# A 5x5 convolution as matmuls: tiles of 4 by 8 pixels in three blocks of 128 rows, weights built by two engines

### What does this kernel compute?

```python
# _L1_conv: DIM 8, HEADS 32, TOTAL 128; x (8, 128, 64, 64) after a norm over channels
qkv = conv1x1(x, w_qkv)                              # 384 channels
# depthwise 5x5 (w_dw: 384 x 1 x 5 x 5), padding 2, then grouped 1x1 (w_pw: 384 x 4, groups of 4 channels)
agg = grouped1x1(depthwise5x5(qkv, w_dw), w_pw)
out = relu_linear_att(concat(qkv, agg))              # 32 heads of 8 channels: relu(q) (relu(k)^T [v, 1])
x = x + batchnorm(conv1x1(out, w_proj))
```

### What does the change do?

The tile becomes 4 by 8 pixels (128 tiles) and the group 4 channels, so a row block is again 128 rows, but three blocks (views) of 128 rows reach the whole stencil: two of them are `patches` read at two row offsets, and the third, `by_columns`, holds the left and right edges, copied from `patches` in pieces of 32 partitions. The 48 steps g stay, each with two groups of 4 channels. For each step the weights are two 128x384 matrices: GpSimd builds one, and the second is built by ScalarE in four operations of 128x96, but every fourth one by GpSimd. TensorE runs two times three products of 128 columns. The taps differ per group of 4, so they take 128 x 32 x 96 words for each of q, k and v in turn, in one buffer that is refilled in four slices of 8 groups for keys and again for values, on the queue of the other loads. Patches, the stored result and the loads between them have runs of 128 words instead of 256. At the end of the first layer three edge copies are VectorE's and one is ScalarE's. The order of tokens in the whole kernel follows the tiles; in the first layer this splits products of 512 columns in two of 256, and loads of row statistics in twice as many.

```diff
-VIEWS, WEIGHTS = 4, 4
-
-BORDERED = HB * HB + HB
+QC, VIEWS, WEIGHTS = 4, 3, 4
+GROUPS4, POSITIONS = C // QC, 32
+ROWS_T, COLS_T = SIDE // 4, SIDE // 8
+TILED = ROWS_T * COLS_T
+
+BORDERED = TILED + COLS_T
+SLICES = 4
...
+                            for b in range(2):
+                                last = to_channels(bank(0), 0, c, b, start=True, stop=True)
+                            last.then_inc(own["step_pe"], 1)
...
+def patches_of(d, patches, j, q, e, at=slice(0, GROUPS4)):
+
+    a, first = q // 2, (q % 2 * 2 + e) * 32 + q // 2 * 16
+    src = d["qkv"][0:1, j, 2 * q + e, :, :].rearrange("a (g c) (f n) -> (a c f) g n", c=QC, f=4)[:, at, :]
+    return patches[j % 2][first:first + 16, at, a * COLS_T:a * COLS_T + TILED], src
+
+
+def move_edge(patch, edge, side, v, at=slice(0, GROUPS4)):
+
+    grid = lambda t: t.rearrange("p g (r w) -> p g r w", w=COLS_T)
+    of, to = 0 if side else 96, side * 64 + v * 32
+    src = grid(patch[of:of + 32, at, v * COLS_T:v * COLS_T + TILED])
+    dst = grid(edge[to:to + 32, at, :])
+    left, right = slice(0, COLS_T - 1), slice(1, COLS_T)
+    return (dst[:, :, :, left], src[:, :, :, right]) if side else (dst[:, :, :, right], src[:, :, :, left])
...
+                for side, v in ((1, 0), (1, 1), (0, 0)):
+                    move(side, v)
...
+    by_pool = lambda g: g % 4 == 3
...
+        weight = [sb(f"weight{k}", [128, 2, VIEWS, 128]) for k in range(WEIGHTS)]
+
+        view = [[patches[k][:, :, v * COLS_T:v * COLS_T + TILED] for k in range(2)] for v in range(2)] + [by_columns]
...
+        def wait_for_taps(engine, g):
+            if g >= PER_J and g % PER_SLICE == 0:
+                engine.wait_ge(taps_loaded[g // PER_J, g % PER_J // PER_SLICE], 16)
+            if g >= WEIGHTS:
+                engine.wait_ge(group_pe, g - WEIGHTS + 1)
...
+                def load_taps(j, n):
+
+                    sp.wait_ge(group_pe, (j - 1) * PER_J + (n + 1) * PER_SLICE)
+                    at = slice(n * 2 * PER_SLICE, (n + 1) * 2 * PER_SLICE)
+                    sp.dma_start(dw[:, at, :], d["dw"][:, j * GROUPS4:(j + 1) * GROUPS4, :][:, at, :]).then_inc(taps_loaded[j, n], 16)
+
+                def load_x(p):
+                    at = slice(p * 2 * CH, (p + 1) * 2 * CH)
+                    sp.dma_start(kept["X"][:, at], d["x2"][0, :, at]).then_inc(x_loaded, 16)
...
                 for dst, name in large:
                     sp.dma_start(dst, d[name]).then_inc(weights_loaded, 16)
-                for p in range(QUADS):
-                    at = slice(p * 2 * CH, (p + 1) * 2 * CH)
-                    sp.dma_start(kept["X"][:, at], d["x2"][0, :, at]).then_inc(x_loaded, 16)
+                load_taps(1, 0)
+                load_x(0)
+                load_x(1)
+                load_taps(1, 1)
+                load(4)
+                load_x(2)
+                load_taps(1, 2)
+                load_x(3)
                 for q in range(QUADS):
-                    src = d["qkv"][0:1, 0, q, :, :].rearrange("a c (f n) -> (a c) f n", f=PH)
-                    sp.dma_start(kept["queries"][q][:, :].rearrange("c (f n) -> c f n", f=PH), src).then_inc(own_loaded, 16)
-                for half in loaded:
-                    load(half)
+                    src = d["qkv"][0, 0, 2 * q:2 * q + 2, :, :].rearrange("e c n -> c e n")
+                    sp.dma_start(kept["queries"][q][:, :].rearrange("c (e n) -> c e n", e=2), src).then_inc(own_loaded, 16)
+                load_taps(1, 3)
+                load(5)
 
                 sp.wait_ge(read_done, PER_J)
                 for h in range(QUADS):
-                    dst = d["agg"][0:1, :, :, h * N:(h + 1) * N].rearrange("a (g c) f n -> (a c f) g n", c=GC)
-                    sp.dma_start(dst, out[on(h), :, :]).then_inc(stored, 16)
+                    dst = d["agg"][0:1].rearrange("a (g c) f n -> (a c f) g n", c=QC)[on(h)]
+                    sp.dma_start(dst, out[on(h), :, :].rearrange("p g (i n) -> p (g i) n", i=2)).then_inc(stored, 16)
+                for n in range(SLICES):
+                    load_taps(2, n)
...
-                    if g >= WEIGHTS:
-                        pool.wait_ge(group_pe, g - WEIGHTS + 1)
-                    shape = [128, VIEWS * QUADS, GC, PH]
-                    taps = dw[:, g, :].rearrange("p (t f) -> p t f", f=PH).unsqueeze(2).broadcast_to(shape)
-                    mix = pw[:, g, :].unsqueeze(1).unsqueeze(3).broadcast_to(shape)
-                    nc.gpsimd.tensor_tensor(weight[g % WEIGHTS][:, :, :].rearrange("p t (q c f) -> p (t q) c f", c=GC, f=PH), taps, mix, ALU.mult).then_inc(weight_done, 1)
+                    wait_for_taps(pool, g)
+                    for i in range(2 if by_pool(g) else 1):
+                        n = 2 * g + i
+                        shape = [128, VIEWS, QC, POSITIONS]
+                        taps = dw[:, n % GROUPS4, :].rearrange("p (v t) -> p v t", v=VIEWS).unsqueeze(2).broadcast_to(shape)
+                        mix = pw[:, g, i * QC:(i + 1) * QC].unsqueeze(1).unsqueeze(3).broadcast_to(shape)
+                        nc.gpsimd.tensor_tensor(weight[g % WEIGHTS][:, i, :, :].rearrange("p v (c t) -> p v c t", c=QC), taps, mix, ALU.mult).then_inc(weight_pool, 1)
...
-                    pe.wait_ge(weight_done, g + 1)
+                    pe.wait_ge(weight_pool, built_by_pool(g))
+                    pe.wait_ge(weight_act, built_by_act(g))
...
-                    if j == 0:
+                    for i in range(2):
+                        at, n = slice(i * TILED, (i + 1) * TILED), 2 * (g % PER_J) + i
                         for v in range(VIEWS):
-                            last = nc.tensor.matmul(ps[:, g % BANKS, 0:N], weight[g % WEIGHTS][:, v, :], view[v][0][:, g, :], start=(v == 0), stop=(v == VIEWS - 1))
-                    else:
-                        for k in range(2):
-                            on_patches = slice(k * 128, (k + 1) * 128)
-                            for v in range(VIEWS):
-                                last = nc.tensor.matmul(ps[:, g % BANKS, on_patches], view[v][j % 2][:, g % PER_J, on_patches], weight[g % WEIGHTS][:, v, :],
-                                                        start=(v == 0), stop=(v == VIEWS - 1))
+                            pair = weight[g % WEIGHTS][:, i, v, :], view[v][j % 2][:, n, :]
+                            last = nc.tensor.matmul(ps[:, g % BANKS, at], *(pair if j == 0 else pair[::-1]), start=(v == 0), stop=(v == VIEWS - 1))
...
+                def weights(g):
+                    wait_for_taps(act, g)
+                    if by_pool(g):
+                        return
+                    for c in range(QC):
+                        last = nc.scalar.activation(weight[g % WEIGHTS][:, 1, :, c * POSITIONS:(c + 1) * POSITIONS], dw[:, (2 * g + 1) % GROUPS4, :].rearrange("p (v t) -> p v t", v=VIEWS),
+                                                    ACT.Copy, scale=pw[:, g, QC + c:QC + c + 1])
+                    last.then_inc(weight_act, 1)
+
+                for g in range(WEIGHTS):
+                    weights(g)
...
-                        to = (keys if j == 1 else values)[:, :, at:at + GC].rearrange("p (q f) c -> p q f c", f=PH)
-                        nc.scalar.activation(to, ps[:, g % BANKS, 0:N].rearrange("p (q c f) -> p q f c", c=GC, f=PH), ACT.Relu if j == 1 else ACT.Copy).then_inc(read_done, 1)
+                        to, of = (keys if j == 1 else values)[:, :, at:at + GC], ps[:, g % BANKS, 0:N].rearrange("p (c f) -> p f c", f=POSITIONS)
+                        nc.scalar.activation(to, of, ACT.Relu if j == 1 else ACT.Copy).then_inc(read_done, 1)
+                    if g + WEIGHTS < GROUPS:
+                        weights(g + WEIGHTS)
```

More of the change, by code:

```diff
@@ L914, in phase_ffn0 @@
         x2_stored, qkv_stored, queries_stored = sem("x2_stored"), [sem(f"qkv_stored{k}") for k in range(2)], {q: sem(f"queries{q}_stored") for q in (2, 3)}
-        borders_done, patches_loaded, moved_dve = sem("borders_done"), [sem(f"patches{q}_loaded") for q in range(QUARTERS)], sem("moved_dve")
+        borders_done, patches_loaded, moved_dve, moved_act = sem("borders_done"), [sem(f"patches{q}_loaded") for q in range(QUARTERS)], sem("moved_dve"), sem("moved_act")
+        loads_of = lambda q: 32 * (2 if q < EARLY_PATCHES else 1)
         consts = [(ones[:, :], "tile_ones"), (minus_high[:, :], "minus_high"), (back32[:, :, :], "group_back"), (gb[:, :], "gb"), (ident[:, :], "ident")]
@@ L943, in _ @@
                     sp.dma_start(dst, d[name]).then_inc(const_loaded, 16)
-                for dst, name in zip(conv_weights, ("pw", "dw")):
-                    sp.dma_start(dst[:, :, :], d[name]).then_inc(conv_loaded, 16)
+                for dst, src in zip(conv_weights, (d["pw"], d["dw"][:, 0:GROUPS4, :])):
+                    sp.dma_start(dst[:, :, :], src).then_inc(conv_loaded, 16)
                 def store_x2(q):
@@ L959, in store_one @@
                     sp.wait_ge(copied, number[c, j] + 1)
```

(95 more changed lines are left out.)

71 lines of the change are left out of this document (30 added, 41 removed).

### Where does the old version spend its time?

How to read it: one execution, slowest core, us unless ns; L and a number is a source line. 1 busy time by engine, 2 the same in 40 slices (tenths; PEclk the granted TensorE clock), 3 DMA queues, 4 the chain that set the end, 5 groups by cost and what they waited for, 6 DMA issues and landing times. The chain is left out here.

```text
span 640.0 us, 8197 instructions; the slowest of 8 cores (636.7 to 640.0 us)
## 1 busy us (share of the span) xinstructions
PE 561.4 (88%) x3032; PEld 379.7 (59%) x3032; DVE 357.9 (56%) x540; ACT 284.5 (44%) x479; POOL 180.6 (28%) x153
## 2 busy tenths in 40 slices
PE   4999999997687649978688699999889889999997
PEld 2585757575554235545366589999834455656664
DVE  0047695958544530463646338793355758686553
ACT  3738475754244225656245322221013547354442
POOL 0023040505546464541400179786000000000000
PEclk9969999998595559989689999999979979999999
DMA  8991473001000050001614699631000081717920
GB/s 216 336 338 43 134 205 96 37 5 39 1 1 1 17 149 1 34 0 50 181 50 157 222 236 303 206 86 47 1 1 0 6 248 34 263 51 223 312 75 33
DMA packets 31723, 70.99 MB, mean 111 GB/s; under 512 B 5836, under 2 KB 18636, under 8 KB 29212
## 3 DMA queue, kind: packets, MB, share of 16 engines
q1 hardware_dynamic: 31492, 69.95, 35.9%
q0 software_dynamic: 192, 0.53, 0.3%
HBM read 56.21 MB, written 14.26 MB: 110 GB/s over the span
## 5 line engine op out<-in xcount | busy, mean ns | idle before, releaser
L1398 POOL TENSOR_TENSOR c_weight<-dw,pw 128x512 f32<-128x512 f32 x48 | 66.9, 1408 | 58.9 <-POOLq L2079 43.9
L1847 ACT ACTIVATE k_query<-d_ps,k_mb 128x512 f32<-128x512 f32 x64 | 43.4, 687 | 49.0 <-PE d_ps L1759 48.1
L1770 PE MATMUL d_ps<-patches 128*128 128x512 f32 x128 | 64.9, 594 | 0.1
L1979 DVE TENSOR_TENSOR patches<-k_query,by_columns 128x512 f32<-128x512 f32 x64 | 43.8, 689 | 35.9 <-PE d_ps L1770 28.8
L1430 PE MATMUL c_ps<-c_weight,patches 128*128 128x128 f32 x384 | 53.4, 275 | 0.0
L1430 PEld LDWEIGHTS c_ps<-c_weight,patches 128*128 128x128 f32 x384 | 48.1, 192 | 0.9 <-POOL c_weight L1398 0.8
L1757 PE MATMUL d_ps<-d_tnh,k_w1h 128*128 128x512 f32 x64 | 48.4, 756 | 0.0
L1016 PE MATMUL b_ps<-b_hid,w2s 128*128 128x512 f32 x64 | 36.1, 649 | 0.0
L1006 PE MATMUL b_ps<-b_tnh,w1h 128*128 128x512 f32 x32 | 21.0, 656 | 14.4 <-POOL b_tnl L1185 11.5
L558 POOL TENSOR_TENSOR by_columns<-patches,l_rp 128x1024 f32<-128x1024 f32 x4 | 10.3, 2566 | 79.8 <-DVE l_prod L706 42.4
L1110 ACT ACTIVATE b_hid<-b_ps,w1s 128x512 f32<-128x512 f32 x32 | 21.6, 685 | 16.4 <-PE b_ps L1008 15.7
(11 more groups left out here) (352 smaller groups left out, 1312.2 us busy)
## 6 DMA issues: line engine op xcount, KB each, us to landing
by_columns<-scratch_gates SPq DMA_DIRECT2D x32, 512.0 KB, 9.9
images<-in_xr SPq DMA_DIRECT2D x8, 1024.0 KB, 13.9
patches<-in_xr SPq DMA_DIRECT2D x8, 1024.0 KB, 16.9
patches<-scratch_qkv SPq DMA_DIRECT2D x8, 512.0 KB, 5.6
scratch_qkv<-b_qkv SPq DMA_DIRECT2D x4, 768.0 KB
images<-in_x SPq DMA_DIRECT2D x1, 2048.0 KB, 9.9
scratch_x<-images SPq DMA_DIRECT2D x4, 512.0 KB, 6.9
k_X<-scratch_x SPq DMA_DIRECT2D x4, 512.0 KB, 9.9
```

The costliest lines, as they stand in the source:

```text
L1398: nc.gpsimd.tensor_tensor(weight[g % WEIGHTS][:, :, :].rearrange("p t (q c f) -> p (t q) c f", c=GC, f=PH), taps, mix, ALU.mult).then_inc( ...
L1770: nc.tensor.matmul(moe_bank(c), w2[:, e, :], scaled[n % HIDS][:, :], start=False, stop=(e == E - 1)).then_inc(moe_pe, 1)
L1847: nc.scalar.activation(hid[n % HIDS][:, :], hid_bank(n), ACT.Gelu, bias=b1[:, n % E:n % E + 1]).then_inc(hid_done, 1)
L1979: nc.vector.tensor_tensor(scaled[n % HIDS][:, :], hid[n % HIDS][:, :], buf[k][:, n % 2 * CH:(n % 2 + 1) * CH], ALU.mult).then_inc(scaled_d ...
```

### How long did it take before?

| | before |
|---|---|
| time, median of 3 runs | 642.86 us (642.03 to 644.38) |
| the profiled execution's own time | 641.61 us |
| its span on the slowest core | 640.0 us (the cores 636.7 to 640.0) |
| TensorE (PE) busy | 561.4 us, 88% |
| VectorE (DVE) busy | 357.9 us, 56% |
| ScalarE (ACT) busy | 284.5 us, 44% |
| GpSimd (POOL) busy | 180.6 us, 28% |
| DMA | 31723 packets, 70.99 MB |

### What was expected?

TensorE was taken to bound the convolution stage, its products running back to back. From 642.9 us, less 22 for products, plus 2 for weights, 7 for the queue and 1.5 ahead of the stage: 631.4, rounded to 631 us, range 619 to 643.

### Did it help?

New time over old: 1.0314, so slower.

The changed kernel takes 663.16 us (median of 4 runs, 661.34 to 665.16) against 642.8 us: a ratio of 1.0314, with an interval from 1.0278 to 1.035. It is 20 us slower. Each time is the median of all runs of a kernel, and one of the four behind the 650.2 us of experiment 5 fell in a slower state of the chip (691.6 us; the other three have a median of 649.2 us).

What follows compares the result with a forecast made beforehand.

Steps and rivals of the forecast that it cites:

- The products will cost 22 us less: Convolution stage: 288 products of 128 columns on TensorE at 0.231 us each take 66.6 us, 22 us less than before.
- The weights cost 2 us: Convolution stage: GpSimd's and ScalarE's weight builds must keep 1.39 us a step, GpSimd without slack beside VectorE; 2 us charged.
- the line through two larger ones: ScalarE's weight operations: a line through 385 ns at 256 columns and 598 ns at 512 gives about 0.25 us for 96.
- The queue costs 7 us: DMA queue in the stage: the first values tap slice lands near 417 us, TensorE wants it near 410; 7 us charged.
- Ahead of the stage 1.5 us: Before the convolution: loading the last patches in shorter runs and the first layer's split products cost about 1.5 us.
- The way to the other side: Rival: 128-word runs take as long as 256-word ones, TensorE waits some 25 us for taps, 647 us; chance of slower 0.10.

Runs made afterwards that it cites:

- experiment 5: The changed kernel with each load of patches written to 32 partitions instead of 16, same number of loads, bytes and runs of 128 words; 650.17 us, ratio to before 1.0106.

### Why was the prediction wrong?

The prediction was 631 us, faster by 12; the kernel takes 663.2 us, slower by 20. The direction was wrong, and the time lies outside the range of 619 to 643 us.

**The main cause.** Each load of patches in the changed kernel writes 16 partitions instead of 32, and such a load moves about half as much per second. In the first 14 us of the convolution stage a core moved 109 GB/s (mean of the eight), against 195 GB/s in the kernel before. With the same number of loads, the same bytes and the same short runs, but written to 32 partitions, the rate was 198 GB/s and the kernel took 650.2 us, 13 us less: the stage went from 95.3 to 84.6 us and the gap ahead of it from 8.3 to 4.5 us. The Trainium skill, "SBUF — State Buffer", section "Door 1: The DMA port swizzle (why `[64,N]` ≈ `[32,N]`)", says that a transfer's bandwidth depends on how many of 16 SBUF ports its partitions reach, and lists, for a transfer of 1 MiB, partitions 0 to 15 as 4 ports at 104 GB/s and 0 to 31 as 8 ports at 189 GB/s. The traces agree: 109 GB/s with loads of 16 partitions, 198 GB/s with loads of 32.

**The second cause, outside the stage.** The other order of tokens costs 7 us in the first layer: the row statistics come in 24 loads instead of 12, at about 0.6 us of issue each, and reach ScalarE 5.2 us later, and products of 512 columns are split in two of 256. With both put back, the kernel took 655.6 us, 7.6 us less. 13.0 and 7.6 us make 20.6 us, about the whole slowdown; the two were not put back together, so the sum is arithmetic. That accounts for the 20 us of slowdown, not for the 12 us that were to be gained: with loads to 32 partitions, another 10.4 us went when the tap slices were left out and the runs made long again (639.7 us).

Step by step:

- *The products will cost 22 us less.* The price was right: the queries' 96 products took 24 us for a forecast of 22.2 us, though the granted clock was only 0.81 in their first 14 us. What failed is the reading that TensorE would still bound the stage. It took 95.3 us for products worth 66.6 us. Of the 28.7 us between, TensorE stood idle for 18.2 us. The rest is mostly the clock: the mean granted clock of the stage was 0.88 against 0.98 before, and it fell around the pauses (0.72 in 12 us of which TensorE was busy for 4.7). About 90 of the 576 matmul records started 0.21 us apart, as at 1.2 GHz, and the others 0.115 us apart, as at 2.4 GHz, which makes some 9 us (an estimate). No term of the sum allowed for this.
- *The weights cost 2 us.* They were mis-sized. With patches loaded to 32 partitions, long runs and no tap slices, so with the queue's work as it was before the change, the stage still took 75.1 us, 8.5 us above the columns' price. A ScalarE operation of 96 columns takes 363 ns, not the 250 ns of the line through two larger ones, but four in a row overlap and take 1.16 us, so ScalarE keeps up. GpSimd does not: beside VectorE's copies a build takes 1577 ns and the copy 1544 ns, alone 827 ns and 1086 ns. At 1.25 builds a step that is 1.97 us against the 1.39 us that the step was to take. TensorE stood idle for 4.4 us of that stage (mean of the cores); on the slowest core its idle time inside the stage, 4.6 us, was all put down to GpSimd's builds. That is what the weights cost where 2 us were charged. Most of the other 4 us is the lower clock of the stage's start (0.75 in its first 12 us on that core); about 3 us by the spacing of the matmul records, an estimate.
- *The queue costs 7 us.* This is the term that failed most. Of the stage's 28.7 us above the price of its columns, 10.7 go when the loads reach 32 partitions and 9.5 more without the tap slices and with long runs: 20.2 us for 7. The sum worked out how many bytes stood in the queue, and took the rate of the kernel before for them, though the diff showed loads of `first:first + 16` partitions. It also charged for the first tap slice of the values alone, which was to land near 417 us; on the slowest core GpSimd could go on with it at 448.7 us, and the four slices for the keys had come late before.
- *Ahead of the stage 1.5 us.* Measured 12.3 us: 6.9 in the first layer and 5.4 in the gap. The row statistics, 5.2 us by the time that ScalarE took them up, were named in the description of the change but not priced; their loads stand ahead of a wait of ScalarE. The gap holds the last patches, again loaded to 16 partitions; 3.8 us of it went when they were written to 32.
- *The way to the other side: a run of 128 words costs as much as one of 256, and 647 us.* The time was on that side and beyond it, but for another reason. With 16 partitions and long runs the kernel took 657.3 us, 6 us less, where this rival priced the short runs at 16 us (647 against 631), and with 32 partitions a packet of 512 bytes took 48 ns where one of 1024 bytes took 80 ns. The packets of the changed kernel averaged about what those of before did only because they went to half the partitions.

### What carries over to other kernels?

When a change alters the shape of a load, count the partitions that one load writes, beside its bytes and the length of its runs: at 16 the queue gave half of what it gave at 32, and everything that stands behind in that queue is late by as much. Data that must be refilled while it is used stands behind the bulk loads and stores of the same queue: without the refills the kernel took 11.3 us less. Whether another place in the queue would have been enough was not tried. Where TensorE gets faster, price its suppliers with their neighbours running: GpSimd's build nearly doubled beside VectorE's copies, and a doubled count of small loads cost 5 us where one engine waited for the last.

### What was not expected of the hardware?

- Packets are slow by where they land: the same 512 bytes took 88 ns on average in loads to 16 partitions and 48 ns in loads to 32; 1024 bytes took 153 and 80 ns.
- A DMA share of about 1.1 in the records went with 105 GB/s on one core and with 239 GB/s on another, so the share tells that the queue is full and not that bandwidth is used. The first is the changed kernel from 378 to 392 us; the second, below, the kernel with 32 partitions, long runs and no tap slices:

```profile
376.00:390.00 14.00, 13.70 (x98) 13.73 (x99) 4.54 (x4) 10.85 (x40) 10.75 (x11) 0.78 1.10 239
```

- GpSimd and VectorE take turns. In the kernel with 32 partitions, long runs and no tap slices, each build beside copies of 32x1792 ran about 1670 ns and each copy about 1604 ns, one build to one copy, a pair every 1.64 us; alone they take 827 and 1086 ns. A small instruction waits as long as a large one: VectorE's product of 128x1 took 0.79 us beside a build, below first, and 0.16 us in the changed kernel, below second, where GpSimd did nothing.

```profile
409.24 0.79 DVE L1544 TENSOR_TENSOR k_bnv<-k_bn,k_bnv 128x1 f32<-128x1 f32 x1
```

```profile
416.03 0.16 DVE L1549 TENSOR_TENSOR k_bnv<-k_bn,k_bnv 128x1 f32<-128x1 f32 x1
```

  So beside GpSimd's builds most VectorE instructions waited 0.5 to 0.6 us each, whatever their length. The Trainium skill, "SBUF — State Buffer", section "SBUF: two separate sides", calls the port pair that the two share an exclusive lock, which one of them holds for its whole instruction while the other blocks. The turns agree with a lock, but not with one held from the start to the end of both records: a pair of turns took 1.64 us where the two alone take 1.91 us.
